# Head outputs of a cross-attention: one 512-column product for both probability parts, halves summed on VectorE

## The chip, the cores and the metric

The kernel runs on the eight cores of one Trainium2 chip. Each core works on its own 256 rows of the input (half a batch entry of 512 rows) and the cores exchange nothing. The metric is device time in microseconds (us), that of the slowest core. A core has five engines with queues of their own, each worked off strictly in order: TensorE (PE; the rows of its weight loads are called PEld), VectorE (DVE), ScalarE (ACT), GpSimd (POOL) and SyncE (SP, which here issues the DMAs). They are tied together by semaphores alone: an instruction waits until a counter has reached a value, and raises another when it is done.

## The reference, cut to what matters

Four layers follow one another, each `x = x + tanh(gate) * layer(layernorm(x))`: a small attention, a SwiGLU network, a cross-attention with 16 heads, and a mixture of experts. The change touches the cross-attention alone:

```
q = (hidden_states @ Wq).reshape(B, Sq, H, D)
k = (encoder_hidden_states @ Wk).reshape(B, Skv, H, D)
v = (encoder_hidden_states @ Wv).reshape(B, Skv, H, D)
q = rmsnorm(q, gq)
k = rmsnorm(k, gk)
scores = jnp.einsum('bqhd,bkhd->bhqk', q, k) * scale
attn = jax.nn.softmax(scores, axis=-1)
out = jnp.einsum('bhqk,bkhd->bqhd', attn, v)
out = out.reshape(B, Sq, H * D)
return out @ Wo
```

On one core there are 256 query rows, 512 keys, 16 heads of 128 columns.

## The kernel before, in words

**Split products.** Every matrix operand is held as a high part and a low part (the value rounded to a shorter format, and the remainder, both in a type that TensorE multiplies in one pass). A product is three products added in PSUM: high times high, high times low, low times high. The helper `three` (lines 151 to 155) issues them. So each result that feeds another product is split: ScalarE copies it out of PSUM as the high part, VectorE subtracts that from the same PSUM to get the low part.

**The attention loop.** TensorE's order is written out by hand (the loop over `h` below `heads_out`, 16 turns). In turn h it issues: `probs_t(h)`, eight transposes of the probabilities of head h into two PSUM banks (j = 0 and 1, line 1399); `scores(h+1)`, six products of 512 columns (lines 1385 to 1389); for h up to 12 `queries`, twelve products of 256 columns for a later pair of heads; `out_product` of earlier heads (lines 1425 to 1428, three products of 512 columns each, one or more a turn by the table `OUT_FIRST`: two a turn up to turn 6, one from turn 7, three in turns 13 and 14, two in turn 15); in even turns from 2 to 12 `queries_t`, four transposes; and last `heads_out(h)`, four key chunks by `three`, twelve products of 256 columns. Turns 0 and 1 differ: turn 0 also does leftovers of the query and value projections. An odd turn is therefore shorter than an even one, and turns from 7 on are shorter than those before.

**What the other engines do in a turn.** ScalarE, in this order: `head_hi(h-1)` (line 813, the high part of the previous head's output, 256 columns), the two copies of the transposed probabilities of head h (line 842, the high part, 512 columns each, the "probability copies"), a weight tile's high part in some turns, the two exponentials of head h+1 (line 807), and in between query copies and squares. VectorE: `head_lo(h-1)` (line 1094), in turn 1 then a value remainder (`kv_vector`, line 508), `probs_lo(h, 0)` (line 1088, the low part of the transposed probabilities), for both row tiles of head h+1 the maximum (line 1066) and the bias from it (line 1072), `probs_lo(h, 1)`, then `normalise(h+1)`: reciprocal (line 1079) and scaling (line 1083) for both row tiles. After that come, in even turns, `queries_lo` (line 1061) and in all turns up to 12 `query_sums` (line 1056). GpSimd makes the low parts of the weight tiles (line 329) and a few small powers.

**What ties turns together.** `probs_t(h+1)` needs both scalings of head h+1; the second transpose of a turn is the first that reads the second row tile. So the scores, maximum, exponential and scaling of one head must be done while TensorE works through the rest of a turn. `heads_out(h)` waits until the output bank has been emptied by `head_lo(h-1)`, and for the low parts of the probabilities. `out_product(h, t)` waits for `head_hi(h)` ahead of its first product and for `head_lo(h)` ahead of its third.

**After the loop** five more `out_product`s follow, the residual and the last layer norm, and the experts, each step of which starts from TensorE's or VectorE's end of the one before.

Of the kernel before, what the change touches and what calls it, by code (L numbers as in the profile page):

```python
# [7 lines left out]
ALU = mybir.AluOpType  # L8
ACT = mybir.ActivationFunctionType
# [141 lines left out]
def three(nc, out, a_hi, a_lo, b_hi, b_lo, first, last):  # L151

    nc.tensor.matmul(out, a_hi, b_hi, start=first, stop=False)  # L153
    nc.tensor.matmul(out, a_hi, b_lo, start=False, stop=False)  # L154
    return nc.tensor.matmul(out, a_lo, b_hi, start=False, stop=last)  # L155
# [7 lines left out]
def f32(ap):  # L163
    return ap.bitcast(F32)


def build(nc, x_in, ctx_in, wa_in, wkv_in, wb_in, wc_in, wd_in, cols_in, gate_in, b2_in, out):
    ctx = ExitStack()
    with ctx:
        def sb(name, shape, dt=F32):  # L170
            return ctx.enter_context(nc.sbuf_tensor(name, shape, dt))

        def sem(name):
            return ctx.enter_context(nc.semaphore(name))
# [36 lines left out]
        W_hi = sb("W_hi", [P, RING, TILE], F32R)  # L211
        W_lo = sb("W_lo", [P, RING, TILE], F32R)
        CP = sb("CTX_OR_PROBS", [P, 2, TILE], F32R)
        QH = sb("HIDDEN_OR_QUERIES", [P, 2, 512], F32R)
        KT = sb("KT", [P, H * 2 * S], F32R)
        V012 = sb("V012", [P, 3, 2, SC, 512], F32R)
# [3 lines left out]
        PS = ctx.enter_context(nc.psum_tensor("PS", [P, 8, 512], F32))  # L220

        CTh, CTl = (CP[:, k, :].rearrange("p (c n) -> p c n", c=CC) for k in range(2))
        PTh, PTl = (CP[:, k, :].rearrange("p (c n) -> p c n", c=SC) for k in range(2))
        K32 = WORK[:, 2048:4096].rearrange("p (t n) -> p t n", t=SC)

        FIRST_COLS = GCOLS + E
# [9 lines left out]
        def values(q):  # L236
# [22 lines left out]
        q_mm, q_cp, q_pow, q_sq, qt_mm, q_hi, q_lo, vq, rq, s_mm, c_max, c_nb, c_exp, c_rsum, c_nrm, c_t_mm, c_t_hi, c_t_lo = (  # L259
            sem("c_" + n) for n in ("q_mm", "q_cp", "q_pow", "q_sq", "qt_mm", "q_hi", "q_lo", "vq", "rq", "s_mm", "max", "nb", "exp", "rsum", "nrm",  # L260
                                    "t_mm", "t_hi", "t_lo"))
        pv_mm, o_hi, o_lo, wo_mm, c_acc = (sem("c_" + n) for n in ("pv_mm", "o_hi", "o_lo", "wo_mm", "acc"))
        last_rows = sem("last_rows")
        gate_ld, b2_zero, gate_hi, gate_lo, b2_hi, b2_lo, tri = (
            sem("d_" + n) for n in ("gate_ld", "b2_zero", "gate_hi", "gate_lo", "b2_hi", "b2_lo", "tri"))
# [266 lines left out]
        def head_parts(h):  # L532

            at = 2 * S * h
            return KT[:, at:at + N], KT[:, at + N:at + 2 * N]

        EH = [[KT[:, 2048 * s + 512 * k:2048 * s + 512 * (k + 1)].rearrange("p (i n) -> p i n", i=IC) for k in range(2)]
              for s in range(2)]
# [35 lines left out]
        with nc.Block() as block:  # L574
# [123 lines left out]
            def _(act):  # L698
# [110 lines left out]
                                         accum_out=SUMS[:, t:t + 1]).then_inc(c_exp, 1)  # L809

                def head_hi(h):
                    act.wait_ge(pv_mm, h + 1)
                    nc.scalar.activation(head_parts(h)[0], PS[:, O_BANK, 0:N], ACT.Copy).then_inc(o_hi, 1)

                for task in GAP_FILL[:3]:
                    kv_scalar(act, task)
# [16 lines left out]
                copy_queries(1, 0)  # L833
                square_queries(1, 0)
                for h in range(H):
                    if h:
                        head_hi(h - 1)
                    for j in range(2):
                        act.wait_ge(c_t_mm, 2 * h + j + 1)
                        if h and j == 0:  # L840
                            act.wait_ge(pv_mm, h)
                        nc.scalar.activation(CP[:, 0, 512 * j:512 * (j + 1)], PS[:, T_BANK + j, :], ACT.Copy).then_inc(c_t_hi, 1)  # L842
                    for tile in FIRST_RELEASES.get(h, []):
                        tile_after(act, tile)
                    if h == 0:
                        tile_after(act, ("Wq", 0))
                    if h + 1 < H:
                        exps(h + 1, 0)
                    if h == 0:
                        copy_queries(1, 1)  # L850
                    if 0 < h < H - QUERY_LEAD and h % 2 == 0:
                        copy_queries((h + QUERY_LEAD) // 2, 1)
                    if h + 1 < H:
                        exps(h + 1, 1)
                    if h == 0:
                        split_queries(1)
                        kv_scalar(act, GAP_FILL[7])
                        square_queries(1, 1)
                    if h + QUERY_LEAD < H and h % 2:
                        copy_queries((h + QUERY_LEAD) // 2, 0)  # L860
                        square_queries((h + QUERY_LEAD) // 2, 0)
                    for tile in SECOND_RELEASES.get(h, []):
                        tile_after(act, tile)
                    if h and h % 2 == 0 and h + 2 < H:
                        split_queries(h // 2 + 1)
                        square_queries(h // 2 + 1, 1)
                    if h == 8:

                        act.wait_ge(gate_ld, 64)
                        act.wait_ge(pv_mm, 4)  # L870
                        nc.scalar.activation(GWh, GATE_RAW[:, :, :], ACT.Copy).then_inc(gate_hi, 1)
# [49 lines left out]
            def _(dve):  # L921
# [163 lines left out]
                def probs_lo(h, j):  # L1085
                    half = slice(512 * j, 512 * (j + 1))
                    dve.wait_ge(c_t_hi, 2 * h + j + 1)
                    nc.vector.tensor_tensor(CP[:, 1, half], PS[:, T_BANK + j, :], f32(CP[:, 0, half]),  # L1088
                                            ALU.subtract).then_inc(c_t_lo, 1)

                def head_lo(h):
                    dve.wait_ge(o_hi, h + 1)
                    hi, lo = head_parts(h)
                    nc.vector.tensor_tensor(lo, PS[:, O_BANK, 0:N], f32(hi), ALU.subtract).then_inc(o_lo, 1)

                query_sums(0, 0)
                query_sums(0, 1)
# [7 lines left out]
                query_sums(1, 0)  # L1105
                for h in range(H):
                    if h:
                        head_lo(h - 1)
                    if h == 1:
                        kv_vector(dve, GAP_FILL[7])  # L1110
                    probs_lo(h, 0)
                    if h + 1 < H:
                        for t in range(T):
                            maximum(h + 1, t)
                    probs_lo(h, 1)
                    if h + 1 < H:
                        normalise(h + 1)
                    if h == 0:
                        queries_lo(1)
                    if h and h % 2 == 0 and h + 2 < H:  # L1120
                        queries_lo(h // 2 + 1)
                    if h + QUERY_LEAD < H:
                        query_sums((h + QUERY_LEAD) // 2, (h + 1) % 2)
                    if h == 8:
                        dve.wait_ge(gate_hi, 1)
                        nc.vector.tensor_tensor(GWl, GATE_RAW[:, :, :], f32(GWh), ALU.subtract).then_inc(gate_lo, 1)
# [87 lines left out]
            def _(pe):  # L1214
# [188 lines left out]
                def heads_out(h):  # L1403
                    vh, vl = values(h // 4)
                    d = slice(h % 4 * HD, (h % 4 + 1) * HD)
                    if h:
                        pe.wait_ge(o_lo, h)
                    else:
                        pe.wait_ge(q_cp, 2 * T)
                    for c in range(SC):  # L1410
                        pe.wait_ge(c_t_lo, 2 * h + c // 2 + 1)
                        last = three(nc, PS[:, O_BANK, 0:N], vh[:, c, d], vl[:, c, d], PTh[:, c, :], PTl[:, c, :], c == 0,
                                     c == SC - 1)
                    last.then_inc(pv_mm, 1)

                def out_product(h, t):
# [200 lines left out]
```

## Time and profile before

Three runs took 316.86, 316.96 and 317.02 us (median 316.96). The profiled execution took 317.61 us in all; on the core that was profiled, the slowest, the span from the first to the last instruction was 315.9 us (the other cores: 313.9 to 315.3 us). The granted TensorE clock was full on every core.

| engine | busy us | share of the span | instructions |
|---|---|---|---|
| PE | 310.0 | 98% | 1989 |
| PEld | 279.3 | 88% | 1989 |
| DVE | 228.4 | 72% | 410 |
| ACT | 215.5 | 68% | 374 |
| POOL | 151.2 | 48% | 113 |

A product's row reads longer than the distance to the next one, since products are pipelined and their ends are modelled; what a product costs is the distance between starts. The same holds, less strongly, of VectorE and ScalarE: an instruction's row may overlap the next by some 0.1 us. The attention loop runs from 148.8 to 248.2 us of the span.

### The profile page before, as it was taken

Reading aid. Unit: us, or ns where it says so; the run is one execution under the profiler, and the core shown is the slowest. Engines: PE = TensorE matmul, PEld = TensorE weight load, DVE = VectorE, ACT = ScalarE, POOL = GpSimd, SP = SyncE. Lnnn points to the kernel's source line nnn. Section 1 sums busy time; section 2 is a strip of 40 time slices with the busy share of each in tenths; the row PEclk is TensorE's granted clock in tenths of the full one; section 3 lists DMA queues with packets and bytes.
Section 4 is the critical chain, followed back from the end, with each engine's and each line's share of the span. In section 5 each row is a group of like instructions: output and inputs, shape, how many; then the busy total and the mean of one; then the engine's idle time right before and its main releaser. Section 6 shows DMA issues by size and latency. Waiting matters only on the chain.

```text
span 315.9 us, 5442 instructions; the slowest of 8 cores (313.9 to 315.9 us)
## 1 busy us (share of the span) xinstructions
PE 310.0 (98%) x1989; PEld 279.3 (88%) x1989; DVE 228.4 (72%) x410; ACT 215.5 (68%) x374; POOL 151.2 (48%) x113
## 2 busy tenths in 40 slices
PE   7999999999999999999999999999999999999996
PEld 7888899989989989889999999999988888898995
DVE  1798757755745646778988888998998558966664
ACT  3587785865765865768978686897776657856640
POOL 1346684097098396591545352453334543353510
PEclk9999999999999999999999999999999999999999
DMA  4932416626526527332211412123100515476601
GB/s 101 229 129 109 130 73 199 208 74 205 182 71 203 169 92 232 103 107 94 70 73 68 133 54 82 66 70 133 68 0 12 190 53 169 152 228 164 235 4 66
DMA packets 11456, 37.92 MB, mean 120 GB/s; under 512 B 1547, under 2 KB 1803, under 8 KB 11430
## 3 DMA queue, kind: packets, MB, share of 16 engines
q1 hardware_dynamic: 11286, 37.32, 36.8%
q8 instruction: 16, 0.26, 0.4%
q10 hardware_dynamic: 144, 0.26, 0.3%
q14 instruction: 10, 0.08, 0.1%
HBM read 37.05 MB, written 0.52 MB: 119 GB/s over the span
## 4 chain that ended last, share of the span: by engine, by line
PE 96%; DMA 2%; ACT 1%; DVE 1%; issue 0%
PE PS L153 18%; PE PS L155 18%; PE PS L154 18%; PE PS L414 14%; PE PS L1399 5%; PE PS L1425 2%; PE PS L1389 2%; PE PS L1385 2%; PE PS L1426 2%; PE PS L1428 2%; PE PS L1386 2%; PE PS L462 2%; DMA RAW<-ctx_t 2%; PE PS L1308 2%; PE PS L1374 1%; PE PS L1253 1%
## 5 line engine op out<-in xcount | busy, mean ns | idle before, releaser
L329 POOL TENSOR_TENSOR W_lo<-RAW,W_hi 128x1024 fp32r<-128x1024 f32 x34 | 82.5, 2431 | 66.7 <-ACT W_hi L319 65.2
L319 ACT ACTIVATE W_hi<-RAW 128x1024 fp32r<-128x1024 f32 x64 | 67.7, 1060 | 14.0 <-DMA RAW<-wd 5.8
L153 PE MATMUL PS<-XTh,W_hi 128*128 128x256 f32 x200 | 56.9, 285 | 0.1
L154 PE MATMUL PS<-XTl,W_hi 128*128 128x256 f32 x200 | 56.6, 283 | 0.0
L155 PE MATMUL PS<-XTh,W_lo 128*128 128x256 f32 x200 | 56.6, 283 | 0.0
L329 DVE TENSOR_TENSOR W_lo<-RAW,W_hi 128x1024 fp32r<-128x1024 f32 x30 | 40.2, 1345 | 14.7 <-ACT W_hi L319 14.4
L153 PEld LDWEIGHTS PS<-XTh,W_hi 128*128 128x128 f32 x200 | 38.3, 191 | 1.1 <-DVE XTl L398 0.5
L154 PEld LDWEIGHTS PS<-XTl,W_hi 128*128 128x128 f32 x200 | 38.3, 192 | 0.6
L155 PEld LDWEIGHTS PS<-XTh,W_lo 128*128 128x128 f32 x200 | 38.3, 192 | 0.0
L414 PE MATMUL PS<-W_hi,CTX_OR_PROBS 128*128 128x512 f32 x124 | 33.6, 395 | 0.0
L514 POOL TENSOR_TENSOR RK<-SSK,NHALF 128x4 f32<-128x4 f32 x16 | 20.2, 1264 | 23.5 <-DVE SSK L499 23.5
L807 ACT ACTIVATE PS<-PS,NB,RQ 128x512 f32<-128x512 f32 x32 | 24.0, 749 | 8.0 <-DVE NB L1072 8.0
L414 PEld LDWEIGHTS PS<-W_hi,CTX_OR_PROBS 128*128 128x128 f32 x124 | 22.3, 189 | 4.3 <-DVE KT L503 0.3
L1088 DVE TENSOR_TENSOR CTX_OR_PROBS<-PS,CTX_OR_PROBS 128x512 fp32r<-128x512 f32 x32 | 21.9, 686 | 4.4 <-ACT CTX_OR_PROBS L842 4.4
L1083 DVE TENSOR_SCALAR XN<-PS,RSUM 128x512 f32<-128x512 f32 x32 | 24.0, 751 | 1.1
L1066 DVE TENSOR_REDUCE NMAX<-PS 128x1 f32<-128x512 f32 x32 | 21.8, 681 | 0.1
L631 POOL TENSOR_TENSOR RQ<-VQ,NHALF 128x4 f32<-128x4 f32 x8 | 8.1, 1011 | 28.2 <-DVE VQ L1056 28.2
L517 POOL TENSOR_TENSOR WORK<-WORK,RK 128x512 f32<-128x512 f32 x16 | 19.7, 1231 | 1.3
L499 DVE TENSOR_REDUCE SSK<-SQ 128x4 f32<-128x516 f32 x16 | 11.1, 691 | 12.7 <-ACT SQ L486 12.7
L842 ACT ACTIVATE CTX_OR_PROBS<-PS 128x512 fp32r<-128x512 f32 x32 | 17.4, 596 | 2.3 <-PE PS L1399 1.7
L414 PE MATMUL PS<-W_lo,CTX_OR_PROBS 128*128 128x512 f32 x62 | 19.0, 392 | 0.0
L153 PE MATMUL PS<-CTX_OR_PROBS,V 128*128 128x256 f32 x64 | 18.6, 291 | 0.0
(197 smaller groups left out, 798.9 us busy)
## 6 DMA issues: line engine op xcount, KB each, us to landing
RAW<-wb SPq DMA_DIRECT2D x24, 512.0 KB, 3.8
RAW<-wd SPq DMA_DIRECT2D x20, 512.0 KB, 3.9
RAW<-wc SPq DMA_DIRECT2D x16, 512.0 KB, 3.4
RAW<-wkv SPq DMA_DIRECT2D x7, 512.0 KB, 5.8
RAW<-wkv SPq DMA_DIRECT2D x2, 256.0 KB, 3.8
X<-x SPq DMA_DIRECT2D x2, 256.0 KB, 5.8
RAW<-ctx_t ACTq DMA_DIRECT2D x1, 256.0 KB, 6.0
RAW<-wa SPq DMA_DIRECT2D x1, 256.0 KB, 5.8
```

The costliest lines, as they stand in the source:

```text
L153: nc.tensor.matmul(out, a_hi, b_hi, start=first, stop=False)
L154: nc.tensor.matmul(out, a_hi, b_lo, start=False, stop=False)
L155: return nc.tensor.matmul(out, a_lo, b_hi, start=False, stop=last)
L319: nc.scalar.activation(parts(TILES[i])[0], RAW[:, slot, :], ACT.Copy).then_inc(w_hi, 1)
L329: ops.tensor_tensor(lo, RAW[:, raw_of(i)[0], :], f32(hi), ALU.subtract).then_inc(w_lo[LO_ON_VECTOR[i]], 1)
L414: last = nc.tensor.matmul(PS[:, KV_BANK[kv_at(task)], :], stationary, w[:, c * 512:(c + 1) * 512], start=c == 0 and k == 0, stop=c == CC - ...
L514: nc.gpsimd.tensor_tensor(RK[:, t, :], SSK[:, t, :], NHALF[:, 0:4], ALU.pow).then_inc(k_rms, 1)
L517: nc.gpsimd.tensor_tensor(k, k, RK[:, t, :].unsqueeze(2).to_broadcast([P, 4, HD]), ALU.mult).then_inc(k_norm, 1)
L807: nc.scalar.activation(PS[:, S_BANK + t, :], PS[:, S_BANK + t, :], ACT.Exp, bias=NB[:, t:t + 1], scale=RQ[:, h // 2 % 2, h % 2, t:t + 1], ...
L1066: nc.vector.tensor_reduce(NMAX[:, t:t + 1], PS[:, S_BANK + t, :], AX_X, ALU.max, negate=True).then_inc(c_max, 1)
L1083: nc.vector.tensor_scalar(P32[:, t, :], PS[:, S_BANK + t, :], RSUM[:, t:t + 1], None, ALU.mult).then_inc(c_nrm, 1)
L1088: nc.vector.tensor_tensor(CP[:, 1, half], PS[:, T_BANK + j, :], f32(CP[:, 0, half]), ALU.subtract).then_inc(c_t_lo, 1)
```

## The change

For heads 0 to 14 the two products that share the high part of the values become one: the moving operand is the high and the low part of the probabilities side by side (two runs of 256 columns, one in each half of `CTX_OR_PROBS`), and the result fills the whole output bank: high times high in its first half, high times low in its second. The third product (low part of the values) still adds 256 columns to the first half. So a key chunk takes one product of 512 columns and one of 256, in place of three of 256. Head 15 keeps the old form.

The two halves of the bank now have to be added. VectorE does it by a `tensor_reduce` over pairs (element n of the first half with element n of the second) into a new SBUF buffer `O32`, in a new step `head_sum`. `head_hi` and `head_lo` read `O32` (for head 15 still the bank). `heads_out` waits for the sum of the head before (`o_sum`), no longer for its `head_lo`. On ScalarE `head_hi(h-1)` moves behind the first probability copy of turn h. On VectorE `head_sum(h-1)` stands where `head_lo(h-1)` stood, and `head_lo(h-1)` moves behind `probs_lo(h, 0)`, ahead of the maximum.

```diff
+        def head_value(h):
+            return PS[:, O_BANK, 0:N] if h == H - 1 else O32[:, :]
...
                 def head_hi(h):
-                    act.wait_ge(pv_mm, h + 1)
-                    nc.scalar.activation(head_parts(h)[0], PS[:, O_BANK, 0:N], ACT.Copy).then_inc(o_hi, 1)
+                    if h < H - 1:
+                        act.wait_ge(o_sum, h + 1)
+                    else:
+                        act.wait_ge(pv_mm, h + 1)
+                    nc.scalar.activation(head_parts(h)[0], head_value(h), ACT.Copy).then_inc(o_hi, 1)
...
                 for h in range(H):
-                    if h:
-                        head_hi(h - 1)
                     for j in range(2):
                         act.wait_ge(c_t_mm, 2 * h + j + 1)
...
                         nc.scalar.activation(CP[:, 0, 512 * j:512 * (j + 1)], PS[:, T_BANK + j, :], ACT.Copy).then_inc(c_t_hi, 1)
+                        if h and j == 0:
+                            head_hi(h - 1)
...
+                def head_sum(h):
+                    dve.wait_ge(pv_mm, h + 1)
+                    halves = PS[:, O_BANK, :].rearrange("p (k n) -> p n k", k=2)
+                    nc.vector.tensor_reduce(head_value(h), halves, AX_X, ALU.add).then_inc(o_sum, 1)
...
-                    nc.vector.tensor_tensor(lo, PS[:, O_BANK, 0:N], f32(hi), ALU.subtract).then_inc(o_lo, 1)
+                    nc.vector.tensor_tensor(lo, head_value(h), f32(hi), ALU.subtract).then_inc(o_lo, 1)
...
                     if h:
-                        head_lo(h - 1)
+                        head_sum(h - 1)
                     if h == 1:
                         kv_vector(dve, GAP_FILL[7])
                     probs_lo(h, 0)
+                    if h:
+                        head_lo(h - 1)
...
                     if h:
-                        pe.wait_ge(o_lo, h)
+                        pe.wait_ge(o_sum, h)
...
+                        elif c == 0:
+                            nc.tensor.matmul(both, vh[:, c, d], PT[:, :, c, :], start=True, stop=False)
+                            nc.tensor.matmul(PS[:, O_BANK, 0:N], vl[:, c, d], PTh[:, c, :], start=False, stop=False)
+                        else:
+                            nc.tensor.matmul(PS[:, O_BANK, 0:N], vl[:, c, d], PTh[:, c, :], start=False, stop=False)
+                            last = nc.tensor.matmul(both, vh[:, c, d], PT[:, :, c, :], start=False, stop=c == SC - 1)
```

## Rows read from the trace of the kernel before

**Rows 1.** The page's first part: busy us, share of the span, instructions.

```profile
PE 310.0 (98%) x1989; PEld 279.3 (88%) x1989; DVE 228.4 (72%) x410; ACT 215.5 (68%) x374; POOL 151.2 (48%) x113
```

**Rows 2.** Waits from 140 to 262 us: who waited for whom, total us, times, longest.

```profile
PEld PS L1399 <- DVE XN L1083: 0.6, 3, 0.2
```

**Rows 3.** Timeline, TensorE, turn 13: start us, us, engine, line, operation.

```profile
234.38 0.39 PE L1425 MATMUL PS<-W_hi,KT 128*128 128x512 f32 x1
...
236.43 0.28 PE L153 MATMUL PS<-CTX_OR_PROBS,V 128*128 128x256 f32 x1
...
237.86 1.26 PE L1399 MATMUL PS<-IDENT,XN 128*128 128x128 f32 x8
```

**Rows 4.** Timeline, VectorE, turns 7 to 9.

```profile
200.67 0.75 DVE L1083 TENSOR_SCALAR XN<-PS,RSUM 128x512 f32<-128x512 f32 x1
201.34 0.41 DVE L1056 TENSOR_REDUCE VQ<-SQ_Q 128x2 f32<-128x258 f32 x1
...
202.69 0.69 DVE L1088 TENSOR_TENSOR CTX_OR_PROBS<-PS,CTX_OR_PROBS 128x512 fp32r<-128x512 f32 x1 [0.37 <-ACT CTX_OR_PROBS L842]
203.30 0.68 DVE L1066 TENSOR_REDUCE NMAX<-PS 128x1 f32<-128x512 f32 x1
...
206.69 0.75 DVE L1083 TENSOR_SCALAR XN<-PS,RSUM 128x512 f32<-128x512 f32 x1
...
207.96 0.41 DVE L1056 TENSOR_REDUCE VQ<-SQ_Q 128x2 f32<-128x258 f32 x1
...
208.96 0.69 DVE L1088 TENSOR_TENSOR CTX_OR_PROBS<-PS,CTX_OR_PROBS 128x512 fp32r<-128x512 f32 x1 [0.16 <-ACT CTX_OR_PROBS L842]
...
212.91 0.75 DVE L1083 TENSOR_SCALAR XN<-PS,RSUM 128x512 f32<-128x512 f32 x1
```

**Rows 5.** Timeline, ScalarE, the probability copies of turns 8 and 9, one of 12.

```profile
202.06 1.09 ACT L842 ACTIVATE CTX_OR_PROBS<-PS 128x512 fp32r<-128x512 f32 x2 [0.20 <-PE PS L1399]
...
208.33 1.09 ACT L842 ACTIVATE CTX_OR_PROBS<-PS 128x512 fp32r<-128x512 f32 x2
...
226.51 0.60 ACT L842 ACTIVATE CTX_OR_PROBS<-PS 128x512 fp32r<-128x512 f32 x1 [0.21 <-PE PS L1399]
```

**Rows 6.** Timeline, TensorE, where turns 8 and 9 begin.

```profile
201.28 1.18 PE L1399 MATMUL PS<-IDENT,XN 128*128 128x128 f32 x8
...
207.70 0.49 PE L1399 MATMUL PS<-IDENT,XN 128*128 128x128 f32 x3
```

**Rows 7.** Timeline, turn 5's last scaling and the start of turn 6.

```profile
187.19 0.75 DVE L1083 TENSOR_SCALAR XN<-PS,RSUM 128x512 f32<-128x512 f32 x1
...
188.50 1.03 PE L1399 MATMUL PS<-IDENT,XN 128*128 128x128 f32 x8
```

**Rows 8.** Timeline, VectorE in turn 1 and TensorE's start of turn 2.

```profile
155.30 0.41 DVE L1056 TENSOR_REDUCE VQ<-SQ_Q 128x2 f32<-128x258 f32 x1
155.65 0.42 DVE L1094 TENSOR_TENSOR KT<-PS,KT 128x256 fp32r<-128x256 f32 x1
155.99 0.68 DVE L508 TENSOR_TENSOR V<-PS,V 128x512 fp32r<-128x512 f32 x1
156.59 0.68 DVE L1088 TENSOR_TENSOR CTX_OR_PROBS<-PS,CTX_OR_PROBS 128x512 fp32r<-128x512 f32 x1
...
161.56 1.03 PE L1399 MATMUL PS<-IDENT,XN 128*128 128x128 f32 x8
```

**Rows 9.** Timeline, turn 15: probability copies and remainders, and `out_product(14, 0)`.

```profile
245.17 1.09 ACT L842 ACTIVATE CTX_OR_PROBS<-PS 128x512 fp32r<-128x512 f32 x2 [0.75 <-PE PS L1399]
245.32 0.48 PE L1425 MATMUL PS<-W_hi,KT 128*128 128x512 f32 x1
...
245.80 1.29 DVE L1088 TENSOR_TENSOR CTX_OR_PROBS<-PS,CTX_OR_PROBS 128x512 fp32r<-128x512 f32 x2 [0.93 <-ACT CTX_OR_PROBS L842]
245.87 0.39 PE L1428 MATMUL PS<-W_hi,KT 128*128 128x512 f32 x1
```

**Rows 10.** Line 329, weight remainders on VectorE: ns shortest/median/longest, starts.

```profile
L329 DVE TENSOR_TENSOR W_lo<-RAW,W_hi x30: 1192/1226/2062, 20.8 to 304.1; 128x1024 fp32r<-128x1024 f32 x30
```

More of the change, by code:

```diff
@@ L213, in build @@
         CP = sb("CTX_OR_PROBS", [P, 2, TILE], F32R)
+        O32 = sb("O32", [P, N])
         QH = sb("HIDDEN_OR_QUERIES", [P, 2, 512], F32R)
@@ L222, in build @@
         CTh, CTl = (CP[:, k, :].rearrange("p (c n) -> p c n", c=CC) for k in range(2))
-        PTh, PTl = (CP[:, k, :].rearrange("p (c n) -> p c n", c=SC) for k in range(2))
+        PT = CP[:, :, :].rearrange("p k (c n) -> p k c n", c=SC)
+        PTh, PTl = PT[:, 0], PT[:, 1]
         K32 = WORK[:, 2048:4096].rearrange("p (t n) -> p t n", t=SC)
@@ L261, in build @@
                                     "t_mm", "t_hi", "t_lo"))
-        pv_mm, o_hi, o_lo, wo_mm, c_acc = (sem("c_" + n) for n in ("pv_mm", "o_hi", "o_lo", "wo_mm", "acc"))
+        pv_mm, o_sum, o_hi, o_lo, wo_mm, c_acc = (sem("c_" + n) for n in ("pv_mm", "o_sum", "o_hi", "o_lo", "wo_mm", "acc"))
         last_rows = sem("last_rows")
@@ L1406, in heads_out @@
                     if h:
-                        pe.wait_ge(o_lo, h)
+                        pe.wait_ge(o_sum, h)
                     else:
                         pe.wait_ge(q_cp, 2 * T)
+                    both = PS[:, O_BANK, :].rearrange("p (k n) -> p k n", k=2)
                     for c in range(SC):
                         pe.wait_ge(c_t_lo, 2 * h + c // 2 + 1)
-                        last = three(nc, PS[:, O_BANK, 0:N], vh[:, c, d], vl[:, c, d], PTh[:, c, :], PTl[:, c, :], c == 0,
-                                     c == SC - 1)
+                        if h == H - 1:
+                            last = three(nc, PS[:, O_BANK, 0:N], vh[:, c, d], vl[:, c, d], PTh[:, c, :], PTl[:, c, :], c == 0,
+                                         c == SC - 1)
+                        elif c == 0:
[4 more added lines that the diff above has]
+                            last = nc.tensor.matmul(both, vh[:, c, d], PT[:, :, c, :], start=False, stop=c == SC - 1)
                     last.then_inc(pv_mm, 1)
```

## The prediction

> **What bounds the kernel now.** I read the page's first part, then the waits of the attention loop, then the timeline of single turns. The first part shows TensorE busy for 98% of the span and VectorE for 72% [rows 1]; by that alone one would count TensorE's instructions and stop. But the share is a mean over stages. The waits show that in the attention loop TensorE already stood still three times for VectorE's scaling of the probabilities (0.6 us in all) [rows 2], and the timeline shows where: the eight transposes that open turn 8 take 1.18 us [rows 6], against 1.03 us in turn 6 [rows 7]. The scaling they wait for ends at 200.67 + 0.75 = 201.42 us [rows 4], and the second transpose can't start before it. I call this end N. It comes up against TensorE at the start of turns 8, 10, 12 and 14. At the start of turn 6 there is room: scaling done at 187.94, second transpose at 188.50 + 0.10, so 0.66 us [rows 7]. So up to turn 6 TensorE alone sets the pace; from turn 7 on VectorE's chain (transposes, probability copy, remainder, maximum, exponential, scaling) is as long as TensorE's work.
>
> **TensorE's part.** From 234.38 to 236.43 there are nine products of 512 columns, 0.228 us each; from 236.43 to 237.86 twelve of 256, 0.119 us each [rows 3]. A head drops eight products of 256 and gains four of 512: 8 x 0.119 - 4 x 0.228 = 0.04 us saved. The columns streamed stay the same; only the fixed cost of four products goes. Fifteen heads: 0.6 us at most, where TensorE sets the pace. Bounds: a gain of 0.04 is the most that the rows give; a loss can't be excluded, since no row has a moving operand in two runs, and at the worst each 512 would keep TensorE for its row's whole 0.39 us, 4 x 0.39 - 0.95 = 0.6 us lost a head. I take 0.04, by the row of the same form, a product of 512 columns; the far end would need runs to hinder pipelining altogether, and I leave it outside the range.
>
> **VectorE's new and moved work.** `head_sum` reads 512 elements from PSUM. The nearest row is the maximum, also a reduction of 512 from PSUM: 0.68 us [rows 4]. An instruction of 512 elements that waits for nothing lets the next start after 0.60 us (155.99 to 156.59) [rows 8]. Bounds: 0.41 us, a reduction of 258 elements [rows 4], if it cost by outputs; 1.23 us, VectorE's 1024 elements [rows 10], if every element took two steps because neighbours in the read order lie in different halves of the bank. I take 0.68 and 0.60 to the next. On that read order the Trainium skill ("Vector Engine (DVE) Microarchitecture Reference", section 5.2) prices a source that hops at every element at 1.73 ns a column in place of 1.05, which would make some 0.35 us more by estimate; it also states that one stream that alternated between two regions with one output for two reads went at full rate, which is this pattern, though measured in SBUF. No row here shows either.
>
> `head_lo` lets the next start after 0.34 us (155.65 to 155.99) [rows 8]. It now reads two SBUF operands. VectorE's other such group, the weight remainders, has a median of 1.226 and a longest of 2.062 us [rows 10]; at that ratio 0.42 would become 0.71 us. So 0 to 0.3 us more where GpSimd works at the same time; I take 0, as most turns have GpSimd idle or in another phase then. The Trainium skill ("SBUF — State Buffer", section "Who interferes with whom") says that such an instruction shares a read path with GpSimd; the spread of the rows agrees, and it only pushes the sum upward.
>
> What matters is where the two stand. Before, `head_lo` ran while VectorE waited for the probability copy (0.37 us idle before the remainder at 202.69) [rows 4]. Now it stands behind the first remainder and ahead of the maximum, so everything from the maximum to the scaling is 0.35 us late in every turn. `head_sum` stands where `head_lo` stood: where VectorE had idle time it is free, else it delays the remainder.
>
> **Turns 1 to 6.** An odd turn ends 0.35 us later against 0.66 us of room: no loss. Even turns have more room, as they are longer by the query transposes. The exception is turn 1, where VectorE has no gap from 155.30 on [rows 8]: `head_sum` at 155.65, the value remainder at 156.25, the probability remainder at 156.85 in place of 156.59: 0.26 late, with `head_lo` 0.61. The chain from remainder to the end of scaling takes 3.95 + 0.75 us (208.96 to 212.91) [rows 4], so the scaling ends at 156.59 + 4.70 + 0.61 = 161.90, and the second transpose of turn 2 stood at 161.66 [rows 8]: about 0.24 us lost, taking in the 0.08 saved before. Heads 2 to 6 give back 5 x 0.04 = 0.2. At turn 7 TensorE is where it was.
>
> **Turns 7 to 13.** Turn 7: only `head_lo` counts, since `head_sum` fits in VectorE's wait. N of turn 8 is 0.35 us later, plus the 0.04 left: +0.4.
>
> Then pairs of turns, counted from N. Before: copy at N + 0.64 [rows 5], remainder at N + 1.27, maximum 1.88, second scaling 5.27, query sums 6.54, next remainder 7.54, second scaling 11.49, its end 12.24 [rows 4]. After, even turn: `head_sum` follows the query sums (201.34, N - 0.08) after 0.35, so runs from N + 0.27 to 0.95, hidden before the remainder at 1.27. `head_lo` at 1.87, maximum at 2.22, second scaling 5.61, query remainder 6.28, query sums 6.88, `head_sum` 7.23, remainder 7.83. TensorE is no longer the one that releases this remainder: its transposes start at 207.70, N + 6.28 [rows 6], the copy follows at N + 6.91 and lasts 0.60; of two, the second starts 0.49 after the first [rows 5], so the remainder could go at 7.54. The gap that hid `head_lo` is gone, and 0.29 us of `head_sum` shows. Then `head_lo` 0.35, and 3.34 + 0.75 from the maximum to the end of scaling: 7.83 + 0.60 + 0.35 + 4.09 = 12.87 in place of 12.24. Each pair costs 0.6 us (0.57 if the 0.05 us that the even turn's second reciprocal waited for its exponential goes). Pairs 8/9, 10/11 and 12/13: 1.8 us. TensorE's savings in these turns buy nothing. Sum so far at turn 14: +2.2.
>
> On ScalarE the moved `head_hi` waits for the sum (ends at N + 0.95 in even, 7.91 in odd turns, and the copy ahead of it lets go at N + 1.13 or 7.40): in odd turns it holds the second copy, a weight tile and the exponentials behind it until about N + 9.7, when the bias for the exponential arrives anyway. No extra cost. Weight tiles, and SP's loads that wait for their remainders, come 0.3 to 0.9 us late; no wait of TensorE on them shows now, so I cost that at nothing.
>
> **Turns 14 and 15.** Turn 14 is 6.44 us long on TensorE (three output products); VectorE's 1.27 + 0.35 + 4.0 + 0.75 = 6.4 fits, 0.04 saved. In turn 15 there are no scores between the transposes and `out_product(14, 0)`, which needs both parts of head 14. The copy starts at 245.17; it frees ScalarE after 0.49 [rows 5, 9], so `head_hi` runs from 245.66 to 246.04 and the first product, which stood at 245.32, starts at 246.08. `head_lo` follows the remainder of 245.80 by 0.60, ends at 246.82, and the third product moves from 245.87 to 246.86 [rows 9]. That is 1.0 us in which TensorE has nothing else to do. What comes behind (the probability remainder for `heads_out(15)`, done 0.35 later) is in time.
>
> **Sum.** 0.4 + 1.8 - 0.04 + 1.0 = +3.2 us. The profiled execution took 317.61 us with a span of 315.9; its span should become 319.1. Nothing behind the loop has slack to take it back, since every later stage starts from TensorE. On the median of 316.96 that is 320.1 us, 1.0% slower.
>
> **Rivals.**
> *The sum is slow* (20%). If `head_sum` costs up to 1.23 us, turn 1 loses 0.55 more, turn 7 0.24, each pair 0.55 + 0.14: 2.9 us more at most, 323.0; half of that 321.5. For it: neighbours in different halves. Against: nothing in the rows. The hop price of the skill's page would put it at 321.7.
> *Only the last head pays* (12%). If VectorE's chain has room that the rows hide (instructions that overlap more when they don't wait), turns 8 to 13 lose nothing, and turn 15's 1.0 and turn 1's 0.2 stand against 0.5 saved: 317.8. For it: only 0.6 us of waits. Against: pairs of turns of 12.24 us with waits in each.
> *TensorE's saving decides* (8%). The not-slower side: from the point where VectorE has 0.6 us of room a pair and turn 15's product is hidden, 15 x 0.04 remain, 316.4. For it: 72% busy. Against: VectorE's chain is at its limit already, and turn 15 has nothing to hide behind [rows 2, 4, 9].
>
> **How the numbers follow.** The forecast has 60%, its own range 319.2 to 321.2 (a pair at 0.4 to 0.7, turn 15 at 0.8 to 1.1, up to 0.3 of contention). 8 in 10 lie between 318.0 and 322.8: that leaves out the third rival, most of the second and the far end of the first. A measurement can tell about 0.2% from no change. Faster needs the third rival (5%); within 0.2% the rest of it and a share of the second (8%); slower 87%.
>
> **What would show it.** `head_sum` at 0.68 us; waits of TensorE's transposes on the scaling growing from 0.6 to 2 us or more, at turns 2, 8, 10, 12, 14; pairs of turns of 12.8 us; a gap of 0.8 to 1 us on TensorE before `out_product(14, 0)` or its third product; heads of turns 2 to 6 shorter by 0.04. Turns 8 to 13 at their old length would make it wrong, as would a longer `head_sum`.

## The result, and the profile after

The changed kernel took 322.07 us (median of six executions, 320.96 to 322.81) against 316.91 us for the kernel before on the same chip (316.83 to 317.04): a ratio of 1.0159, with a 95% interval of 1.0138 to 1.0180. It is 5.2 us slower; 3.2 had been forecast. The profiled execution took 322.61 us with a span of 320.9 us on its slowest core, core 2 (the other cores 317.9 to 319.4 us).

The page's first part and the engines' shares of its chain of waits, after:

```profile
PE 311.3 (97%) x1929; PEld 276.0 (86%) x1929; DVE 237.5 (74%) x425; ACT 214.2 (67%) x374; POOL 151.5 (47%) x113
PE 77%; DVE 17%; issue 2%; ACT 2%
```

TensorE has 60 products fewer than in [rows 1] and VectorE 15 instructions more, as the change says. The busy share of TensorE hardly moved (98% to 97%), which would tell nothing; the chain does. The same line of it for the kernel before:

```profile
PE 96%; DMA 2%; ACT 1%; DVE 1%; issue 0%
```

VectorE's share of the chain went from 1% to 17%.

The waits of the attention loop, after (engine, line and tile, who was waited for, total us, times, longest), where [rows 2] had a single line of 0.6 us:

```profile
PEld PS L1415 <- DVE XN L1092: 3.2, 6, 0.7
PE PS L1415 <- DVE XN L1092: 1.8, 4, 0.5
PEld PS L1390 <- ACT SQ L796: 1.7, 4, 1.0
PE PS L1449 <- ACT KT L822: 0.6, 1, 0.6
PEld PS L1452 <- DVE KT L1108: 0.4, 1, 0.4
```

The first two are the transposes of the probabilities waiting for the scaling. The last two are `out_product(14, 0)` waiting for the two parts of head 14. The third is `queries_t` waiting for a square of ScalarE's. In the waits of the kernel before its row is

```profile
PEld PS L1374 <- ACT SQ L790: 0.6, 3, 0.2
```

so one wait of 1.0 us is new, and it was not foreseen (its cause stands at turn 10 below).

The transposes that open turns 8, 10, 12 and 14, TensorE's timeline after (start us, us, engine, line, operation, count, idle time before it):

```profile
200.67 0.27 PE L1415 MATMUL PS<-IDENT,XN 128*128 128x128 f32 x1
201.40 0.99 PE L1415 MATMUL PS<-IDENT,XN 128*128 128x128 f32 x7 [0.45 <-DVE XN L1092]
...
214.26 0.98 PE L1415 MATMUL PS<-IDENT,XN 128*128 128x128 f32 x7 [0.46 <-DVE XN L1092]
...
227.75 0.98 PE L1415 MATMUL PS<-IDENT,XN 128*128 128x128 f32 x7 [0.43 <-DVE XN L1092]
...
240.51 0.98 PE L1415 MATMUL PS<-IDENT,XN 128*128 128x128 f32 x7 [0.46 <-DVE XN L1092]
```

In [rows 6] the eight of turn 8 stood as one group of 1.18 us. Now the first goes alone and seven wait. From one such wait to the next: 12.86, 13.49 and 12.76 us, where the same pairs of turns took 12.24, 12.20 and 12.14.

To see where the time came in, I read each turn's length, from its first transpose to that of the next turn, and for turn 15 to the first store of the output. The loss of a late scaling appears in the turn whose second transpose waits. In sum_twice, both_back, six_heads, five_heads, before_again and after_again most cores show a granted TensorE clock of about 0.81 up to about 175 us and 1.00 from turn 2 or 3 on; so the table begins with turn 2, and the totals of these six are compared with each other, on a core as noted.

| kernel (core) | turn 2 | 3 to 7 | 8 | 9 | 10 | 11 | 12 | 13 | 14 | 15 to store | total |
|---|---|---|---|---|---|---|---|---|---|---|---|
| before (5) | 6.95 | 32.77 | 6.42 | 5.82 | 6.39 | 5.81 | 6.41 | 5.73 | 6.67 | 67.81 | 150.78 |
| after (2) | 7.28 | 32.60 | 6.96 | 5.86 | 7.72 | 5.84 | 6.94 | 5.76 | 7.12 | 68.92 | 155.00 |
| order_only (0) | 6.95 | 32.78 | 6.76 | 5.83 | 6.76 | 5.82 | 6.79 | 5.73 | 7.00 | 68.96 | 153.38 |
| product_only (0) | 6.94 | 32.64 | 6.42 | 5.81 | 6.37 | 5.81 | 6.41 | 5.72 | 6.64 | 67.79 | 150.55 |
| tiles_later (3) | 7.27 | 32.64 | 6.80 | 5.87 | 6.99 | 5.84 | 6.93 | 5.76 | 7.13 | 68.94 | 154.17 |
| head14_old (3) | 7.28 | 32.65 | 6.91 | 5.87 | 7.72 | 5.84 | 6.94 | 5.76 | 7.15 | 67.80 | 153.92 |
| sum_twice (1) | 7.37 | 34.07 | 7.15 | 6.47 | 7.71 | 6.38 | 7.14 | 6.39 | 7.16 | 69.26 | 159.10 |
| both_back (2) | 6.93 | 32.59 | 6.77 | 5.89 | 7.00 | 5.79 | 6.97 | 5.77 | 7.16 | 67.75 | 152.62 |
| six_heads (2) | 6.94 | 32.64 | 6.91 | 5.81 | 6.42 | 5.83 | 6.41 | 5.75 | 6.66 | 67.80 | 151.17 |
| five_heads (2) | 6.93 | 32.69 | 6.41 | 5.81 | 6.42 | 5.83 | 6.41 | 5.75 | 6.66 | 67.81 | 150.72 |
| before_again (2) | 6.93 | 32.78 | 6.40 | 5.83 | 6.41 | 5.83 | 6.40 | 5.75 | 6.67 | 67.81 | 150.81 |
| after_again (2) | 6.94 | 32.60 | 6.97 | 5.87 | 7.70 | 5.80 | 6.98 | 5.77 | 7.10 | 68.93 | 154.66 |

Other cores of the same kernel agree within some 0.1 us in the total, but for turn 2 where the clock had just risen. From turn 0's transposes the distance to the first store was 163.52 us before and 167.67 after, so the change costs 4.15 us there, on every core; the remaining 1.0 us of the medians lies outside it (last experiment). In after_again and both_back turn 2 keeps its 6.94 us although the sum stands there too: their turns 0 and 1 ran at the clock of 0.81 and took 13.6 to 14.0 us in place of 12.7, room enough for VectorE. So the loss of a single sum in turn 2 shows at the full clock alone.

Two readings stand behind it. VectorE's groups by shape, after (line, operation, shape, count, busy us, mean ns, idle us before):

```profile
L1103 DVE TENSOR_REDUCE O<-PS 128x256 f32<-128x512 f32 x15 | 10.2, 683 | 0.1
```

`head_sum` took 0.68 us, the price taken from the maximum [rows 4]. And turn 10, VectorE and GpSimd, after:

```profile
214.45 0.68 DVE L1103 TENSOR_REDUCE O<-PS 128x256 f32<-128x512 f32 x1
215.47 0.69 DVE L1097 TENSOR_TENSOR CTX_OR_PROBS<-PS,CTX_OR_PROBS 128x512 fp32r<-128x512 f32 x1 [0.34 <-ACT CTX_OR_PROBS L849]
216.08 1.15 DVE L1108 TENSOR_TENSOR KT<-O,KT 128x256 fp32r<-128x256 f32 x1
217.15 0.68 DVE L1075 TENSOR_REDUCE NMAX<-PS 128x1 f32<-128x512 f32 x1
...
214.55 2.40 POOL L331 TENSOR_TENSOR V<-RAW,V 128x1024 fp32r<-128x1024 f32 x1 [0.91 <-ACT V L321]
...
219.31 0.66 PE L1390 MATMUL PS<-IDENT,SQ 128*128 128x128 f32 x4 [0.56 <-ACT SQ L796]
```

`head_lo`, now with two SBUF operands, took 1.15 us where it takes 0.42 in most turns. GpSimd was making a weight remainder from 214.55 to 216.95, and `head_lo` ended at 217.23, 0.28 behind that. The maximum starts 0.7 us late, with it the exponentials, the square behind them on ScalarE, and the transposes of the queries that TensorE has next. This is the 7.72 us of turn 10. Two more such meetings, VectorE and GpSimd in turns 4 and 6, after:

```profile
174.71 2.39 POOL L331 TENSOR_TENSOR W_lo<-RAW,W_hi 128x1024 fp32r<-128x1024 f32 x1 [1.19 <-ACT W_hi L321]
176.43 0.96 DVE L1108 TENSOR_TENSOR KT<-O,KT 128x256 fp32r<-128x256 f32 x1
...
188.19 2.40 POOL L331 TENSOR_TENSOR W_lo<-RAW,W_hi 128x1024 fp32r<-128x1024 f32 x1 [0.91 <-ACT W_hi L321]
189.85 1.02 DVE L1108 TENSOR_TENSOR KT<-O,KT 128x256 fp32r<-128x256 f32 x1
```

GpSimd ends at 177.10 and 190.59, `head_lo` at 177.39 and 190.87: again 0.29 and 0.28 behind.

### The profile page after: what moved, and what is told of

It is laid out like the page before. It is cut to its first block, busy times and chain, and to the rows that moved or that the text cites. A ratio compares the mean times of both kernels' runs of the same rounds, so it can differ in the third digit from the quotient of the medians.

```text
span 320.9 us, 5337 instructions; the slowest of 8 cores (317.9 to 320.9 us)
## 1 busy us (share of the span) xinstructions
PE 311.3 (97%) x1929; PEld 276.0 (86%) x1929; DVE 237.5 (74%) x425; ACT 214.2 (67%) x374; POOL 151.5 (47%) x113
## 4 chain that ended last, share of the span: by engine, by line
PE 77%; DVE 17%; issue 2%; ACT 2%
PE PS L153 14%; PE PS L154 14%; PE PS L155 14%; PE PS L416 13%; DVE XN L1092 5%; DVE NMAX L1075 4%; PE PS L1415 2%; PE PS L464 2%; DVE CTX_OR_PROBS L1097 2%; PE PS L1234 2%; PE PS L1324 2%; DVE KT L1108 2%; PE PS L1449 1%; PE PS L1452 1%; PE PS L1450 1%
## 5 line engine op out<-in xcount | busy, mean ns | idle before, releaser
L849 ACT ACTIVATE CTX_OR_PROBS<-PS 128x512 fp32r<-128x512 f32 x32 | 18.9, 593 | 14.9 <-PE PS L1415 14.9
L501 DVE TENSOR_REDUCE SSK<-SQ 128x4 f32<-128x516 f32 x16 | 11.0, 690 | 12.7 <-ACT SQ L488 12.7
L1415 PE MATMUL PS<-IDENT,XN 128*128 128x128 f32 x128 | 17.8, 275 | 1.9 <-DVE XN L1092 1.8
```

The source lines that it names most:

```text
L1415: last = nc.tensor.transpose(PS[:, T_BANK + j, c * N + t * P:c * N + (t + 1) * P], P32[:, t, (2 * j + c) * P:(2 * j + c + 1) * P], IDENT[: ...
```

## The experiments

My theory after the result: the order (`head_lo` ahead of the maximum, `head_hi` behind the first copy) and the sum's 0.6 us lengthen VectorE's chain from turn 7 on, by about 3.2 us as forecast; the rest of the loop's loss is `head_lo` meeting GpSimd. The rivals: the product of 512 columns costs TensorE something because of its operand in two runs, or the sum alone makes the loss.

**order_only: the kernel before with the new order alone.** Products, `head_hi` and `head_lo` work on the bank as before.

```diff
-                    if h:
-                        head_hi(h - 1)
...
+                        if h and j == 0:
+                            head_hi(h - 1)
...
-                    if h:
-                        head_lo(h - 1)
...
+                    if h:
+                        head_lo(h - 1)
```

> The kernel before with the changed order alone: `head_hi` behind the first probability copy on ScalarE, `head_lo` behind the first probability remainder on VectorE; products as before, no sum. My theory (VectorE's order is the bound from turn 7 on, and what stands ahead of the maximum is paid in full): no loss up to turn 6, 0.35 us at turn 8, 0.34 us for each of the pairs of turns 8/9, 10/11, 12/13, and 1.0 us in turn 15, together +2.4 us, 319.3 us. Rival (the sum and its products cost the time, the order is only where they fit): within 0.3 us of the kernel before, 316.9.

From turn 0 to the first store 166.10 us, 2.58 more than before. The waits in the loop, order_only:

```profile
PEld PS L1399 <- DVE XN L1083: 2.0, 4, 0.6
PE PS L1399 <- DVE XN L1083: 1.1, 4, 0.3
PE PS L1425 <- ACT KT L813: 0.6, 1, 0.6
PEld PS L1428 <- DVE KT L1094: 0.4, 1, 0.4
```

All the places of loss are there without any sum: even turns from 8 on at 0.33 to 0.38 us (`head_lo` lets the next start after 0.34 [rows 8]), turn 15 at 1.15. More than half of the loss belongs to the order: 2.58 of 4.15 us, where 2.4 were expected. Turn 2 loses nothing here, so its 0.33 us come with the sum.

**product_only: the kernel before with the new products alone.** No sum is made, so what the low part of the probabilities adds stays in the second half of the bank, unread; the order is that of before.

```diff
+                        elif c == 0:
+                            nc.tensor.matmul(both, vh[:, c, d], PT[:, :, c, :], start=True, stop=False)
+                            nc.tensor.matmul(PS[:, O_BANK, 0:N], vl[:, c, d], PTh[:, c, :], start=False, stop=False)
```

> The kernel before with the 512-column products of heads 0 to 14, in the old order, but without the sum: high part and low part are read from the first half of the bank, so that the high values times low probabilities are left out of the result. My theory: only TensorE's 0.03 to 0.04 us a head is left, some 0.4 us less, 316.5 us. Rival (a moving operand in two runs, or a whole bank as the result, costs TensorE what the change lost): 2 to 5 us more than before, 319 to 322.

From turn 0 to the first store 163.24 us, 0.28 less than before, where 0.4 were expected (whole kernel: 1.0028, interval 0.9992 to 1.0064). A head, TensorE's timeline of product_only:

```profile
235.09 0.39 PE L1418 MATMUL PS<-CTX_OR_PROBS,V 128*128 128x512 f32 x1
235.32 0.28 PE L1419 MATMUL PS<-CTX_OR_PROBS,V 128*128 128x256 f32 x1
235.43 0.28 PE L1421 MATMUL PS<-CTX_OR_PROBS,V 128*128 128x256 f32 x1
235.55 0.40 PE L1422 MATMUL PS<-CTX_OR_PROBS,V 128*128 128x512 f32 x1
...
236.50 1.27 PE L1400 MATMUL PS<-IDENT,XN 128*128 128x128 f32 x8
```

A moving operand in two pieces costs nothing more here: 0.23 us to the next start, as for one in one piece [rows 3]. The head takes 1.41 us (235.09 to 236.50) in place of 1.43. The saving is real, and this small; the rival of a slow operand falls.

**tiles_later: the changed kernel with GpSimd's work moved.** The weight tiles of pairs 0, 1 and 3 are released a turn later, so their remainders don't meet `head_lo`.

```diff
+for _h in (3, 5, 9):
+    FIRST_RELEASES[_h + 1] = SECOND_RELEASES.pop(_h)
```

> The changed kernel with three weight tiles (Wo of pairs 0, 1 and 3) released behind the probability copies of the next, even turn in place of the end of turns 3, 5 and 9, so that GpSimd's remainder of them no longer runs while `head_lo` reads two SBUF operands. My theory: `head_lo` of turns 4, 6 and 10 returns from about 1 us to 0.42; only turn 10 is on the path, so 0.6 to 0.75 us less than the changed kernel, 321.4 us. Rival 1 (the long `head_lo` is hidden everywhere): as the changed kernel, 322.1. Rival 2 (the later tiles make TensorE wait): slower than it.

From turn 0 to the first store 166.76 us, 0.9 less than after, a little more than the 0.6 to 0.75 expected. Turn 10 and, last, the group of `head_lo` (count, busy us, mean ns), tiles_later:

```profile
215.29 0.42 DVE L1110 TENSOR_TENSOR KT<-O,KT 128x256 fp32r<-128x256 f32 x1
...
216.47 2.39 POOL L333 TENSOR_TENSOR V<-RAW,V 128x1024 fp32r<-128x1024 f32 x1 [3.63 <-ACT V L323]
...
L1110 DVE TENSOR_TENSOR KT<-O,KT 128x256 fp32r<-128x256 f32 x15 | 6.2, 416 | 0.0
```

The same group after, with its three meetings:

```profile
L1108 DVE TENSOR_TENSOR KT<-O,KT 128x256 fp32r<-128x256 f32 x15 | 8.1, 542 | 0.0
```

All fifteen are at 0.42 us, and turn 10 falls by 0.73, turn 8 by 0.16: the meeting in turn 10 was paid in full, that in turn 6 in small part, that in turn 4 not at all. Theory had only turn 10 on the path; turn 8 is the part that it missed. The contention is the cause of these 0.9 us.

**head14_old: the changed kernel with head 14 in the old form and order.**

```diff
+        NEW = range(H - 2)
...
-                    if h < H - 1:
+                    if h in NEW:
```

> The changed kernel with head 14 also in the old form (three products of 256 columns, no sum, `head_hi` and `head_lo` first in turn 15). My theory: the output product of head 14 finds both parts ready, turn 15 loses its 1.1 us: 321.0 us. Rival (the wait only moves to the probability remainders of head 15, which come later on VectorE): no gain, 322.1 us.

From turn 0 to the first store 166.60 us, 1.05 less than after; all of it in turn 15 (67.80 against 68.92). Turn 15, TensorE and ScalarE, after:

```profile
248.00 0.41 ACT L822 ACTIVATE KT<-O 128x256 fp32r<-128x256 f32 x1
...
248.55 0.47 PE L1449 MATMUL PS<-W_hi,KT 128*128 128x512 f32 x1 [0.65 <-ACT KT L822]
...
249.21 0.50 PE L1452 MATMUL PS<-W_hi,KT 128*128 128x512 f32 x1
```

Against [rows 9], `head_hi` stands behind the copy, the first product waits 0.65 us for it and the third for `head_lo`. ScalarE in head14_old's turn 15:

```profile
246.00 0.38 ACT L828 ACTIVATE KT<-PS 128x256 fp32r<-128x256 f32 x1
247.14 1.09 ACT L857 ACTIVATE CTX_OR_PROBS<-PS 128x512 fp32r<-128x512 f32 x2 [0.75 <-PE PS L1425]
```

In the old order the high part of head 14 is done ahead of the copies, in time that ScalarE waits anyway.

**both_back: the last two edits together.**

```diff
+for _h in (3, 5, 9):
+    FIRST_RELEASES[_h + 1] = SECOND_RELEASES.pop(_h)
...
+        NEW = range(H - 2)
```

> The changed kernel with two of its losses taken away together: the weight tiles of pairs 0, 1 and 3 are released a turn later, and head 14 keeps the three products and the order of before. Theory (the two losses lie on the path one behind the other, the first in turns 8 and 10, the second in turn 15): the distance from turn 0's transposes to the first store falls by the sum of the two measured alone, 0.9 + 1.05, to 165.7. Rival (one of them is a wait that shows at the end of the loop whatever stood before, so that they overlap): 166.6, as with head 14 alone.

From turn 2 to the first store 152.62 us, 2.04 less than after_again, which stood at the same clock (1.95 expected); the whole kernel 1.0067 of before, interval 1.0047 to 1.0088. The two losses add up: they lie on the path one behind the other.

**sum_twice: the changed kernel with a second reduction of the bank.**

```diff
+                    nc.vector.tensor_reduce(DUM[:, :], PS[:, O_BANK, :], AX_X, ALU.add)
                     nc.vector.tensor_reduce(head_value(h), halves, AX_X, ALU.add).then_inc(o_sum, 1)
```

> The changed kernel with one more reduction of the same bank ahead of each head_sum (all 512 columns into one, a value that nothing reads; estimated at 0.6 us from the 0.68 us of head_sum). Theory (from turn 7 on VectorE's own queue bounds each pair of turns, and each sum is paid there in full): twice 0.6 in each of the pairs 8/9, 10/11 and 12/13, once in turns 2, 7/8 and 15, together 5.0 to 6.0 us more than the changed kernel's 167.67 from turn 0's transposes to the first store, so 172.7 to 173.7; turns 1 and 3 to 6 keep their lengths, since their slack covers it. Rival (the even turns wait for the order, head_hi and head_lo behind the queries' copies, and not for VectorE's sum of work): the second reduction is paid where the sum itself is waited for, in turns 2 and 15, 1.2 us, so 168.9.

4.4 us more than after_again, at the same clock, from turn 2 on (159.10 against 154.66), of which 0.43 lie in turn 2; 1.0269 of before in the whole (1.0249 to 1.0289). Its groups:

```profile
L1104 DVE TENSOR_REDUCE DUM<-PS 128x1 f32<-128x512 f32 x15 | 10.2, 681 | 0.0
L1105 DVE TENSOR_REDUCE O<-PS 128x256 f32<-128x512 f32 x15 | 10.2, 680 | 0.0
```

The rival's 1.2 us falls: VectorE's sum of work does bound the turns. But my 5.0 to 6.0 missed as well. Against after, the pairs 7/8 to 13/14 lost 0.60 to 0.79 us each, not 1.2: 0.54 to 0.63 in the odd turn, where VectorE has no gap, and 0.2 or nothing in the even one, where it still had 0.34 us idle before the remainder (turn 10 above). Turn 15 lost 0.34. And turns 3 to 7, of which only the last should pay, lost 1.47: 0.60 in turn 7, but 0.66 in turn 6 and 0.20 in turn 4, which I had counted as slack. My theory took an engine to be without room in every turn where it had been in one.

**six_heads and five_heads: the change for the heads whose sums fall in slack.** First heads 0 and 2 to 6, then without head 6.

```diff
+        NEW = (0, 2, 3, 4, 5, 6)
...
-                    if h < H - 1:
+                    if h in NEW:
```

> The change for heads 0, 2, 3, 4, 5 and 6 alone, whose sums fall in turns 1 and 3 to 7; the other heads keep the three products and the order of before. Theory (in those turns VectorE has slack for the sum, and the product of 512 columns saves 0.03 to 0.05 us a head): 0.2 to 0.25 us less than before from turn 0's transposes to the first store, 163.25 to 163.35, and a median up to 0.2 us below the kernel before. Rival (the sum and the later head_lo delay a scaling at the end of turns 4 to 7 also): 0.3 to 0.9 us more than before, and the first loss seen in turn 6 or 8.

> The change for heads 0, 2, 3, 4 and 5 alone. Theory (what six_heads paid was the sum of head 6 alone, which stands in VectorE's queue of turn 7 and is paid at the transposes of turn 9; the other five sums lie in slack): turn 8, from its transposes to turn 9's, is back at 6.40 us, and from turn 2's transposes to the first store it takes 0.10 to 0.15 us less than before, 150.65 to 150.70; in the median no more than 0.2 us less, which the interval will not tell from no change. Rival (the second scaling of head 5, or the later head_lo of head 4 or 5, is late already): 0.1 to 0.4 us more than before, seen in turn 6 or 8.

six_heads: 0.36 us more than before_again (the kernel before once more, at the same clock) from turn 2 on: 0.51 lost in turn 8 (6.91 against 6.40), 0.14 saved in turns 3 to 7. The whole kernel stood at 1.0011 of before (0.9998 to 1.0023). The rival held. VectorE in turn 7, where the sum of head 6 stands, then the transposes of turn 8, six_heads:

```profile
213.00 0.75 DVE L1100 TENSOR_SCALAR XN<-PS,RSUM 128x512 f32<-128x512 f32 x1
213.66 0.68 DVE L1078 TENSOR_TENSOR HIDDEN_OR_QUERIES<-PS,HIDDEN_OR_QUERIES 128x512 fp32r<-128x512 f32 x1
214.26 0.41 DVE L1073 TENSOR_REDUCE VQ<-SQ_Q 128x2 f32<-128x258 f32 x1
214.59 0.68 DVE L1111 TENSOR_REDUCE O<-PS 128x256 f32<-128x512 f32 x1
215.19 0.68 DVE L1105 TENSOR_TENSOR CTX_OR_PROBS<-PS,CTX_OR_PROBS 128x512 fp32r<-128x512 f32 x1
215.78 0.42 DVE L1116 TENSOR_TENSOR KT<-O,KT 128x256 fp32r<-128x256 f32 x1
...
220.26 0.98 PE L1425 MATMUL PS<-IDENT,XN 128*128 128x128 f32 x7 [0.41 <-DVE XN L1100]
```

Between the scaling at 213.00 and the maximum that follows `head_lo` there is no gap: sum and remainder push the chain, and seven of the transposes that open turn 8 wait 0.41 us for it (in expecting this at turn 9's I was one turn off). five_heads, without that sum, is 0.09 us below before_again (150.72 against 150.81), turn 8 at 6.41; the whole kernel 1.0000 of before (0.9984 to 1.0016). So the theory held there, just short of the 0.10 expected, and the gain is far under what the medians can tell. The most that the products gave in any run is product_only's 0.28 us, with the sums left out.

**before_again and after_again: nothing changed, for the time outside the loop.**

> The kernel before, with nothing changed, run as a kernel of its own: a control for the last output store. In the changed kernels the last store of some cores ends 1.4 to 2.0 us later than that of the others, and the undisturbed cores' spans reach 2.1 us above their median; in 82 spans of the kernel before none lies more than 0.9 us above it. Theory (the late store belongs to something that the changed kernels share): no such span here either, all within 1.0 us of the median of 314.7. Rival (it belongs to the moment at which a kernel is run, not to its code): one span in ten lies 1.2 to 2.6 us above the median, as in the changed kernels. From turn 0's transposes to the first store, both expect 163.5 us.

> The changed kernel, with nothing altered, run once more for what lies outside the loop. Theory (the loop's 4.15 us come in every execution; the rest of the first median's 5.15 us is a last output store that some cores' executions get late): the loop's distance is 167.67 us again on every core, a few per cent of the core spans stand 1.2 us or more above their median, and the difference of the medians is 4.2 to 5.2 us, by how many executions hold such a core. Rival (another 1.0 us belongs to every execution): the difference is 5.0 to 5.3 us without a late core.

before_again: 1.0002 of before (0.9992 to 1.0013). The last output store, queue waits, core 2 and then core 0 of the first profile after:

```profile
SPq L580 <- DMA out<-X: 3.0, 1, 3.0
```

```profile
SPq L580 <- DMA out<-X: 1.4, 1, 1.4
```

In after_again the late store came again (3.3 us on core 0). Against the median of their kernel at the same clock (about 0.91 or 1.00 over the span), 8 of 108 core spans of after and after_again lie 1.2 us or more higher; of 518 spans of the kernel before in the experiments none does, those of before_again among them. Of the six executions behind the 322.07 us, two had such a core (322.61 and 322.81); two had none, but 2.6 and 2.7 us around the span in place of 1.7 to 1.9 (321.90 and 322.24); and the two with neither took 320.96 and 321.32 us, 4.1 and 4.4 above before, which is the loop. On after_again's chip the medians lay 4.9 us apart, within the 4.2 to 5.2 expected, with such a core in three of six executions. Its loop was not at the 167.67 expected but at 168.4 on every core, since turns 0 and 1 ran at the lower clock; from turn 2 on it stands 3.85 above before_again, for want of the loss in turn 2.

What holds the store stands in the traces. The DMA queues from 313 to 325 us (packets, MB, share), core 2 of the first profile after and then its core 0:

```profile
q1 hardware_dynamic: 432, 0.52, 12.6%
q8 instruction: 1, 0.02, 0.7%
```

```profile
q1 hardware_dynamic: 432, 0.52, 12.3%
```

Core 2 has one packet more: 16 KB of program code, fetched from 0.86 to 2.15 us behind the issue of the last store. By 1.35 us all data packets but nine are done, as all are on core 0. The nine (eight of 1 KB, a sixteenth of the store's 128 KB, and one of 4 bytes) start when the fetch ends, and the store lands 3.28 us after its issue (core 0: 1.70). It is so in all seven late stores of the 96 cores traced in the twelve profiles: a fetch begins 0.77 to 1.53 us behind the issue, nine packets start at its end, and the store lands 1.13 to 1.22 us later, 3.06 to 3.73 us after its issue. The other 89 stores land after 1.69 to 1.87 us, and no fetch runs between their issue and their landing.

So the late store is no loss of the loop: part of it queues behind a fetch of code. It comes with the code and not with the moment at which the kernel runs: in the traces of before, before_again, order_only, six_heads and five_heads no core fetches code from 8 us ahead of the last store's issue on, and in the others some do, ahead of the stores, among them or behind. Over all executions, 23 of 324 spans of order_only, product_only, tiles_later, head14_old and sum_twice were late (one of them in order_only), and none of 48 of both_back and of 176 of six_heads and five_heads; that the late ones outside the traces waited for a fetch too is not shown. Open are why the fetch falls there on some cores only, and the 2.6 and 2.7 us around the span, where the kernel before has 1.7 to 1.8 in all executions of the experiments.

## Why the prediction was right or wrong

The side and the places were right; the size was 2 us short, inside the range. The steps:

*TensorE's part* was right. product_only gave 0.28 us from turn 0 on, the 0.02 to 0.05 a head that TensorE's own turns can keep; from turn 7 on it buys nothing.

*The price of `head_sum`* was right at 0.68 us (683 ns against 681 for the maximum), and the rival of a slow sum falls. The Trainium skill ("Vector Engine (DVE) Microarchitecture Reference", section 5.2) measured one stream that alternates between two regions, with one output for two reads, at the full rate. The trace agrees, here for a read from PSUM.

*`head_lo` at 0.35 us on the chain with nothing for contention* is the step of the sum that failed. The 0.35 was right (order_only: 0.34 to 0.38 in turns 8, 10 and 12). Nothing for contention was not, and its upper bound of 0.3 us too low: a meeting cost VectorE 0.54 to 0.73 us, and the loop 0.9 us in all. I had taken contention for a ratio, that of the longest weight remainder to the median one [rows 10]; what the meetings show is a wait until GpSimd's instruction is over, so its price is about what is left of that instruction (0.67, 0.74 and 0.87 us were left in the three). And "most turns have GpSimd idle" is no argument for the turn in which it isn't: the releases at the end of turns 3, 5 and 9 are written in the code, and each gives GpSimd a remainder at the start of the turn behind it.

*Turn 2* was forecast at 0.24, net of what turns 0 and 1 save, and lost 0.33, or 0.29 less their 0.04; *heads 2 to 6* gave back 0.17 where 0.2 was said. *Turn 8*, forecast at 0.4, lost 0.54, of which 0.16 went with the meeting in turn 6.

*The pairs*: 12.87 us forecast; 12.86, 13.49 (with the meeting) and 12.76 came. In the table they are the excess of turns 9 and 10, 11 and 12, 13 and 14: 1.37, 0.56 and 0.48. Without the 0.73 of the meeting that is 1.7 for the forecast 1.8.

*Turn 15*: 1.0 forecast, 1.1 measured, at the two products named.

*Nothing behind the loop* gives time back: held, as what follows `out_product(14, 0)` keeps its length up to the first store (head14_old's 67.80 against 67.81). But the sum had no term for the end, where some 1.0 us of the medians came from; part of that is the last store's wait for a fetch of code, up to 2.0 us on a core that has one.

So the 2 us that were short are 0.9 for the meetings with GpSimd and about 1.0 for the end; the rest of the steps sum to 4.15 - 0.9 = 3.25 against 3.2. That this is so close is in part luck: turn 2 and turn 15 came out 0.05 to 0.1 above their terms and the pairs 0.1 below. The rivals that only the last head pays and that TensorE's saving decides fell with the pairs' lengths.

## What to carry to other kernels

An engine at 72% busy can bound a stage: count a new instruction on each engine's queue turn by turn, less the idle time just ahead of the wait that it would delay. Look first at where it stands, as more than half of this loss came from moving two old steps and not from the new work. When a VectorE instruction gets a second SBUF operand, look where GpSimd works, and price each meeting by what would be left of GpSimd's instruction. When a median moves more than the stage that was changed, look at the DMA queues of the last stores core by core.

## What the runs showed that was not expected

In turn 10 the meeting struck one form alone. While GpSimd ran its remainder, VectorE's instruction with one PSUM and one SBUF operand kept its 0.69 us, and the one with two SBUF operands was held until 0.28 us behind GpSimd's end, as in turns 4 and 6. In sum_twice it was the same three turns and 0.28 us. The Trainium skill ("SBUF — State Buffer", section "Who interferes with whom") names this form as the one that contends with GpSimd's reads, and calls the shared port pair an exclusive lock. The trace agrees: 0.42 us became 0.96, 1.02 and 1.15, by when each began.

A reduction that alternates between the halves of a PSUM bank at every element ran at the rate of one that reads on (683 and 681 ns for 512 elements).

A fetch of 16 KB of code made a store of 128 KB land 1.3 to 2.0 us later, as a sixteenth of the store's data waited for the fetch to end.
